# Linear attention, softmax attention and experts of one language-model layer: maxima units moved, small work moved between engines, experts in runs of four

### Which function is being tuned?

```python
h = hash_embedding(x)                      # (2, 2048, 64): two weighted table rows per token
r = layernorm(h)                           # linear attention, 8 heads, causal, no softmax
Omega = einsum('bti,hij,buj->bhtu', r, Q, r) * tril
h = h + einsum('bhtu,hij,buj->bti', Omega, E, r)
z = layernorm(h); n = rmsnorm(z) * ln1_w
q, k, v = rope(n @ wq.T), rope(n @ wk.T), n @ wv.T   # 4 query heads, 2 key heads, 16 wide
z = z + softmax(causal(q @ k.T / 4)) @ v @ wo.T
flat = rmsnorm(z) * ln2_w
weights = top2(softmax(flat @ router_w.T))           # 8 experts, hidden 170
out = sum_e weights[:, e] * ((silu(flat @ w1[e].T) * (flat @ w3[e].T)) @ w2[e].T)
return h + z + out
```

### What was edited?

Nine maxima units (`BESIDE`, and two more behind the last block's masked products) are worked beside linear attention blocks 4 to 7, four more behind it, and the first row of maxima is turned there; eight units fewer precede the softmax steps. The order within a linear block changes on TensorE, VectorE and ScalarE; the sum of squares of the embedding's norm goes from two VectorE instructions to ScalarE's accumulate, the splitting of the row maxima to GpSimd. In softmax attention, copies out of PSUM and the squares go to ScalarE and the spreading of shares to GpSimd. The experts go in runs of four, four and three tiles a block, with eight result tiles for six.

```diff
-        hh_tiles = [pexp[:, 1, s, :] for s in range(NH)] + [pexp[:, 0, s, :] for s in (2, 3)]
+        spent = Vn[:, :, :].rearrange("p n w -> p (n w)")
+        hh_tiles = [pexp[:, 1, s, :] for s in range(NH)] + [pexp[:, 0, s, :] for s in (2, 3)] + [spent[:, s * BLK:(s + 1) * BLK] for s in range(2)]
         HU, SLOTS = RING, len(hh_tiles)
...
-        EARLY = 12
-        FROM_CHUNKS = (2, 4, 6, 8)
+        BESIDE = {4: [(0, 1), (1, 2)], 5: [(2, 3), (3, 4)], 6: [(4, 5), (5, 6)], NBLK - 1: [(6, 7), (7, 8), (8, 9)]}
+        FROM_CHUNKS = (9, U_END[0], 13, 15)
...
+            done, out = FROM_CHUNKS[-1], []
             for g in range(len(STEPS)):
...
-                give(u, u % 2 if u < FROM_CHUNKS[2] else u % 4 if u < U_END[0] else (3, 4, 5)[u % 3])
+                give(u, 4 if u < FROM_CHUNKS[0] else u % 2 if u < FROM_CHUNKS[2] else 2 + u % 2)
...
+            if not last_steps(i):
+                put("y_squares", i, act=product + 1)
             return product + 1
 
         def put_x(i, summed):
             put("x_norm", i, pool=summed)
             turned = free_step(summed + 3)
             put("x_turn", i, pe=turned)
-            put("x_turned", i, dve=turned + 1)
             product = free_step(turned + 2)
             put("x_product", i, pe=product)
-            put("x_keep", i, dve=product + 1)
+            if last_steps(i):
+                put("x_turned", i, dve=turned + 1)
+                put("x_keep", i, dve=product + 1)
+            else:
+                put("x_turn", i, act=turned)
...
+        RUNS = [[n * NKT + j for j in run] for n in range(NBLK) for run in ((0, 1, 2, 3), (4, 5, 6, 7), (8, 9, 10))]
+        for i in (BPS, BPS + 1):
+            put("spread", i, pool=shares_known)
+            g = free_step(shares_known + 3)
...
+        FINISH_AT = 7
         TILE_EVENTS = {e: [[] for _ in range(NBLK * NKT)] for e in ("pe", "act", "dve", "pool")}
...
+        ends = [run[-1] for run in RUNS]
+        after = ends.index(25)
+        beside("top_logits", 2, dve=ends[after])
+        beside("top_exp", 2, act=ends[after])
         for d, name in enumerate(TOP_TWO):
-            beside(name, 2, dve=17 + 3 * d)
-        for i, spread_at, turn_at in ((4, 11, 15), (5, 15, 21), (6, 38, 41), (7, 43, 46)):
-            beside("spread", i, dve=spread_at)
-            beside("turn", i, pe=turn_at, act=turn_at)
+            beside(name, 2, dve=ends[after + 1 + d])
+        after += len(TOP_TWO)
+        for i, d in ((6, 1), (7, 3)):
+            beside("spread", i, dve=ends[after + d])
+            beside("turn", i, pe=ends[after + d + 1], act=ends[after + d + 1])
         for n in range(1, NBLK):
             beside("finish", n - 1, pe=n * NKT + FINISH_AT, dve=n * NKT + FINISH_AT)
 
...
+            def row(j):
+
+                pool.wait_ge(mneg_ok, at(j))
+                wait(pool, mt_ps, at(j - 1))
+                nc.gpsimd.tensor_copy(m3[:, 0, :], mneg[:, 0, :])
+                pool.drain()
+                tt(mneg[:, 1, :], mneg[:, 0, :], m3[:, 0, :], ALU.subtract)
+                tt(m3[:, 1, :], mneg[:, 0, :], m3[:, 0, :], ALU.subtract)
+                pool.drain()
+                tt(m3[:, 2, :], mneg[:, 1, :], m3[:, 1, :], ALU.subtract).then_inc(m3_ok, 1)
+                pool.drain()
+
+            def spread_shares(i):
+                pool.wait_ge(top_ok, at(i // BPS))
+                wait(pool, shares_ps, at(i - 2))
+                nc.gpsimd.tensor_copy(spread[i % 2].rearrange("p t (e k) -> p t e k", e=NE), bcast(tr[:, places(i), :], PER)).then_inc(spread_ok, 1)
+
...
+            def embed_squares(n):
+                act.wait_ge(mean_r, at(n))
+                for t in range(TPB):
+                    last = a.activation(squares[:, t, :], h_all[:, n * TPB + t, :], ACT.Square, scale=float(C), bias=st[:, 0, t:t + 1],
+                                        accum_out=st[:, 1, t:t + 1])
+                last.then_inc(var_r, 1)
...
                     post_squares(n - 1)
                     post_roots(n - 1)
+                queries(n, 1)
+                g_copy(n, 0)
+                if n:
                     h_turned(n - 1)
-                g_copy(n, 0)
+                if n + 1 < NBLK:
+                    embed_squares(n + 1)
                 if n:
                     v_copy(n - 1)
                 if n + 1 < NBLK:
                     root_embed(n + 1)
+                if n > 1:
+                    middle(n - 2)
                 g_copy(n, 1)
                 if n + 1 < NBLK:
                     turned(n + 1)
                 if n == 0:
                     scale_experts()
+            row(0, 5)
             high(NBLK - 2)
             outputs(NBLK - 1)
             middle(NBLK - 2)
             post_squares(NBLK - 1)
...
+            def y_squares(i):
+                act.wait_ge(wo_ok, at(i))
+                for t in range(TPB):
+                    tile = BLOCKS[i] * TPB + t
+                    last = a.activation(squares[:, t, :], x_all[:, tile, :], ACT.Square, accum_out=var2[:, tile:tile + 1])
+                last.then_inc(var2_ok, 1)
...
-            def mean_square(x):
-
-                v.tensor_tensor(sq[:, :, :], x, x, ALU.mult)
-                dve.drain()
-                v.tensor_reduce(st[:, 1, :], sq[:, :, :], AX, ALU.add).then_inc(var_r, 1)
-                dve.drain()
...
+                v.tensor_reduce(st[:, 0, :], h0, AX, ALU.add, negate=True).then_inc(mean_r, 1)
                 dve.drain()
                 center(xp, h0, 0)
-                mean_square(xp)
...
+                    wait(dve, m3_ok, at(j - 1))
                     if k:
-                        v.tensor_reduce(mneg[:, 0, :], mxc[:, :, :, 0:k + 1].rearrange("p h i c -> p (h i) c"), AX, ALU.max, negate=True)
+                        v.tensor_reduce(mneg[:, 0, :], mxc[:, :, :, 0:k + 1].rearrange("p h i c -> p (h i) c"), AX, ALU.max, negate=True).then_inc(mneg_ok, 1)
                     else:
-                        v.tensor_scalar(mneg[:, 0, :], mxc[:, :, :, 0].rearrange("p h i -> p (h i)"), -1.0, None, ALU.mult)
+                        v.tensor_scalar(mneg[:, 0, :], mxc[:, :, :, 0].rearrange("p h i -> p (h i)"), -1.0, None, ALU.mult).then_inc(mneg_ok, 1)
                     dve.drain()
 
-                    wait(dve, mt_ps, at(j - 1))
-                    v.tensor_copy(m3[:, 0, :], mneg[:, 0, :])
-                    dve.drain()
-                    v.tensor_tensor(mneg[:, 1, :], mneg[:, 0, :], m3[:, 0, :], ALU.subtract)
-                    v.tensor_tensor(m3[:, 1, :], mneg[:, 0, :], m3[:, 0, :], ALU.subtract)
-                    dve.drain()
-                    v.tensor_tensor(m3[:, 2, :], mneg[:, 1, :], m3[:, 1, :], ALU.subtract).then_inc(m3_ok, 1)
-                    dve.drain()
+            def units_beside(n, k):
+
+                stands = BESIDE.get(n, [])
+                if k < len(stands):
+                    maxima(*stands[k])
 
             prep_embed(0)
             prep_norm(0)
             for n in range(NBLK):
                 states(n)
-                if n > 1:
-                    rest_of_high(n - 2)
                 if n:
                     post_add(n - 1)
                     post_mean(n - 1)
+                if n > 1:
+                    rest_of_high(n - 2)
+                units_beside(n, 0)
+                omega_mask(n, 0)
+                if n:
                     post_center(n - 1)
-                omega_mask(n, 0)
+                    post_input(n - 1)
+                units_beside(n, 1)
+                if n + 1 < NBLK:
+                    prep_embed(n + 1)
+                omega_mask(n, 1)
+                units_beside(n, 2)
+                if n:
+                    post_rows(n - 1)
+                if n + 1 < NBLK:
+                    prep_norm(n + 1)
+                else:
+                    maxima(FROM_CHUNKS[0], FROM_CHUNKS[1])
                 if n > 1:
                     rest_of_middle(n - 2)
                 if n:
-                    post_input(n - 1)
-                omega_mask(n, 1)
-                if n + 1 < NBLK:
-                    prep_embed(n + 1)
-                    prep_norm(n + 1)
-                else:
-                    maxima(0, FROM_CHUNKS[0])
-                if n:
                     post_rotate(n - 1)
-            maxima(FROM_CHUNKS[0], FROM_CHUNKS[2])
+            maxima(FROM_CHUNKS[1], FROM_CHUNKS[3])
             post_add(NBLK - 1)
             post_mean(NBLK - 1)
-
-
-            maxima(FROM_CHUNKS[2], FROM_CHUNKS[3])
-            maxima(FROM_CHUNKS[3], U_END[0])
-            maxima(U_END[0], U_END[0] + EARLY)
...
-                v.tensor_reduce(var2[:, tiles(i)], sq[:, :, :], AX, ALU.add).then_inc(var2_ok, 1)
-                dve.drain()
+                if last_steps(i):
+                    v.tensor_tensor(sq[:, :, :], x, x, ALU.mult)
+                    dve.drain()
+                    v.tensor_reduce(var2[:, tiles(i)], sq[:, :, :], AX, ALU.add).then_inc(var2_ok, 1)
+                    dve.drain()
...
```

(160 more changed lines are left out.)

17 lines of the change are left out of this document (5 added, 12 removed).

### What does the profiler show before the change?

One profiled execution on the slowest core, in us unless ns is written; L12 is line 12 of the kernel. 1 busy time (PEld: TensorE's weight loads), 2 busy tenths in 40 slices (PEclk: granted clock), 3 DMA queues, 4 the chain that ended last, 5 costly groups with the idle time before them and its releaser, 6 DMA issues.

```text
span 583.4 us, 10760 instructions
## 1 busy us (share of the span) xinstructions
PE 516.8 (89%) x3656; PEld 224.9 (39%) x3656; DVE 414.6 (71%) x815; ACT 305.2 (52%) x625; POOL 244.1 (42%) x251
## 2 busy tenths in 40 slices
PE   0079999998968898999999989999999999999997
PEld 0055555555534353435344334333233333333332
DVE  6556888888769888798988999872208588645543
ACT  2035556445432564557556756667984644444442
POOL 6775777770031002022120020020208778887885
PEclk9999999999987998999999999999999999999999
DMA  3410233332220000001000000000000000000000
GB/s 59 119 19 13 69 102 88 107 105 65 75 90 17 3 1 2 2 1 47 17 3 2 1 1 1 2 2 2 0 2 2 0 10 9 11 9 10 10 1 18
DMA packets 18429, 15.97 MB, mean 27 GB/s; under 512 B 9800, under 2 KB 14664, under 8 KB 18376
## 3 DMA queue, kind: packets, MB, share of 16 engines
q1 hardware_dynamic: 14896, 13.05, 8.0%
q0 software_dynamic: 3072, 2.14, 2.3%
q10 hardware_dynamic: 408, 0.10, 0.1%
HBM read 11.77 MB, written 3.41 MB: 26 GB/s over the span
## 4 chain that ended last, share of the span: by engine, by line
PE 62%; DVE 17%; POOL 6%; issue 6%; ACT 4%; DVEq 3%; DMA 1%; POOLq 0%; ACTq 0%; SPq 0%
PE ps L1495 10%; PE ps L1374 10%; PE ps L1287 9%; PE ps L1359 8%; DVE mxc L954 7%; PE ps L1510 5%; POOL pexp L574 4%; PE ps L1186 3%; PE ps L1244 2%; PE ps L1235 2%; DVE pexp L885 2%; PE ps L1163 2%; PE ps L1174 2%; PE ps L1203 1%; PE ps L1210 1%
## 5 line engine op out<-in xcount | busy, mean ns | idle before, releaser
L733 ACT ACTIVATE pexp<-ps 128x512 f32<-128x512 f32 (+3 forms) x320 | 155.9, 536 | 91.4 <-PE ps L1359 46.1
L954 DVE TENSOR_REDUCE mxc<-ps 128x1 f32<-128x512 f32 (+2 forms) x280 | 172.0, 670 | 25.3 <-PE ps L1287 11.4
L1287 PE MATMUL ps<-Ks,Qs 96*128 96x512 bf16 (+3 forms) x320 | 107.1, 365 | 13.4 <-DVE mxc L954 12.5
L1359 PE MATMUL ps<-Qs,Ks 99*128 99x512 bf16 (+3 forms) x320 | 105.5, 353 | 0.5 <-ACT pexp L733 0.2
L1151 DVE TENSOR_TENSOR emb<-pexp,ps 128x512 f32<-128x512 f32 x88 | 59.8, 687 | 60.6 <-ACT pexp L751 50.3
L1495 PE MATMUL ps<-products,w 64*128 64x512 f32 x352 | 90.2, 622 | 0.5 <-DVE emb L1151 0.4
L751 ACT ACTIVATE pexp<-ps 128x512 f32<-128x512 f32 x88 | 52.4, 597 | 69.6 <-PE ps L1495 64.9
L516 POOL TENSOR_SCALAR var<-var 128x4 f32<-128x4 f32 x8 | 1.6, 204 | 203.7 <-DVE var L1027 203.7
L1374 PE MATMUL ps<-pexp,Vn 128*32 128x512 f32 (+3 forms) x640 | 75.5, 544 | 2.2 <-ACT hT L691 1.3
L484 POOL DMA_INDIRECT emb<-table,rows x64 | 63.0, 984 | 19.5 <-issue 19.5
L574 POOL TENSOR_TENSOR pexp<-emb,rp 128x512 f32<-128x512 f32 x44 | 57.2, 1325 | 32.2 <-DVE emb L1151 32.0
(11 more groups left out here) (194 smaller groups left out, 624.9 us busy)
## 6 DMA issues: line engine op xcount, KB each, us to landing
Qs<-qk_parts SPq DMA_DIRECT2D x48, 64.0 KB
qk_parts<-qkp SPq DMA_DIRECT2D x8, 288.0 KB, 2.5
csb<-cos SPq DMA_DIRECT2D x8, 192.0 KB, 2.7
csb<-sin SPq DMA_DIRECT2D x8, 192.0 KB, 2.9
Ks<-qk_parts SPq DMA_DIRECT2D x48, 32.0 KB
emb<-table,rows POOLq DMA_INDIRECT x64
out<-fin SPq DMA_DIRECT2D x8, 128.0 KB, 1.9
w<-w SPq DMA_DIRECT2D x2, 352.0 KB, 5.2
```

What stands on the lines that cost most here:

```text
L733: a.activation(pexp[:, g % 2, h, off:], score_bank(g, h)[:, off:], ACT.Exp, scale=float(HD) ** -0.5).then_inc(exp_ok, 1)
L954: v.tensor_reduce(mxc[:, h:h + together, t, c], unit_bank(u)[:, 0:together * w].rearrange("p (h s) -> p h s", s=w), AX, ALU.max).then_inc( ...
L1287: last_mm = mm(dst, Qs[0:KSC, BLOCKS[j], h + i, t * P:(t + 1) * P], Ks[0:KSC, batch_blocks(j) + c, (h + i) // 2, 0:w], start=True, stop=(c ...
L1359: last = mm(dst[:, off:], Ks[:, batch_blocks(i) + s // TPB, h // 2, s % TPB * P:(s % TPB + 1) * P], Qs[:, BLOCKS[i], h, off:], start=True, ...
```

### How long did it take before?

| | |
|---|---|
| median of 3 runs | 586.12 us (584.63 to 590.41) |
| the profiled execution | 585.15 us, span 583.4 us, mean granted clock 0.985 |
| TensorE (PE) busy | 516.8 us, 89% |
| VectorE (DVE) busy | 414.6 us, 71% |
| ScalarE (ACT) busy | 305.2 us, 52% |
| GpSimd (POOL) busy | 244.1 us, 42% |
| chain that ended last, by engine | PE 62%, DVE 17%, POOL 6%, issue 6%, ACT 4% |

### What did the forecast say?

TensorE was taken to bound the kernel nearly everywhere. Maxima move 10, linear attention 2, experts 5 and VectorE's freed work 1 made 18 us, with 2 more for the clock: 566 us, range 555 to 580.

### Faster or slower?

Run time went down by 2.8%.

The changed kernel takes 569.99 us (568.3 to 572.64, 4 runs) against 585.4 us of the kernel before on the same chip: ratio 0.9723, 95% interval 0.9654 to 0.9793 (the ratio is taken over all executions, and need not be that of the two medians). Its profiled execution took 568.83 us, with a span of 566.8 us and a mean granted clock of 0.985, which is also that of the kernel before.

What follows compares the result with a forecast made beforehand.

Steps and rivals of the forecast that it cites:

- VectorE's freed work in softmax is off TensorE's path: 1 us: Softmax steps: small work taken off VectorE was claimed not to hold TensorE, so it brings only 1 us.
- The passage to the first scores: From 160 to 195 us: should lose 15 us, with scores starting soon after the last linear block.
- The eight units left to the softmax steps: Softmax attention: units at about 0.45 us of TensorE each, 4 us that cost in full.
- Linear attention: Linear attention: ScalarE squares and new order may return 3 us of idle time; the added units take one back.
- The experts: Expert stage: fewer alternations bring 7 us, of which GpSimd may hold back 2; 5 us in the sum.
- The alternations: Experts: runs of four take away some 20 to 24 switches between gates and downs, 7 us.
- The 12 us of stalls for GpSimd: Experts, part of the strongest slower case: GpSimd and three result slots stall bursts of four gates 0.5 us a run.
- The clock: Granted clock: 2 us more regained, on top of the 18 us from the other terms.
- the one taken back in linear attention: Linear attention: 1 us of the 3 us returned idle time, taken back by the added maxima units.

### Why the prediction came out right in its sum and wrong in its parts

**What made the kernel faster.** The main cause is the small work that left VectorE in the softmax steps. Given to the kernel before alone, it took the time from 584.5 to 572.75 us (ratio 0.9807); taken back from the changed kernel, it left only 0.9948. TensorE's maxima products (280 in all) each need a bank that VectorE has to reduce first, 0.67 us a reduction, and copies, squares, share spreading and row splitting stood in VectorE's queue between the reductions. In the softmax steps TensorE's waits for the reductions fell from 11.2 to 3.4 us, its idle time from 15.6 to 7.7.

**The step that failed most: "VectorE's freed work in softmax is off TensorE's path: 1 us".** Taken back from the changed kernel, this work cost the stage 10.8 us; moved alone in the kernel before, it brought 12.5, of which 1.7 are a drop of the clock that went with it. The prediction had 13.6 us of idle TensorE in the stage, and did not ask what TensorE waited for in them. The waits of that stage in the kernel before answer it: 11.2 of its 15.6 idle us are TensorE's maxima products waiting for VectorE's reductions. VectorE was busy 197.7 us of the stage's 257.4, and 53 of 60 in its middle, so it was not full and still late.

**The passage to the first scores.** Taking nine maxima units out of it and leaving eight to the softmax steps was forecast to shorten it by 15 us, at 4 us each for the linear and the softmax stage. It lost 5.2. Of the missing 10, 6.1 hang on one wait that moved from VectorE to GpSimd: GpSimd's first drain after the gathers takes 5 us, which no TensorE wait showed before, and it now stood between the row maxima and TensorE, which waited 4.5 us and then ran 3.4 us at half the clock. Before, the same product waited 3.1 us for VectorE, which did the splitting. With one more drain right behind the gathers the passage took 19.3 us and the kernel 563.76 (ratio 0.9647). The other 3.7 us stay open. The nine units placed beside linear attention did little: with none there, the kernel took 572.18 us, its ratio within the changed kernel's interval; without the drain's wait this was not run. The eight units left to the softmax steps cost 5.1 us where 4 were forecast (250.0 against 244.9 us with VectorE's small work moved; with it left on VectorE 260.8 against 257.4, and the latter has a drop of the clock worth 1.7 us).

**Linear attention.** Forecast were 3 us returned by the new order and one taken back by the added units; up to its last block the stage grew by 1.3. Both terms were too small. A block without units and without a stall fell from 16.7 to 15.5 us, and with no unit beside them blocks 4 to 6 took 46.9 us against 50.6 before; six units put 4.1 us back, to 51.0. The third part was in no term: VectorE now takes the next block's gathered rows ahead of the second mask, and in block 2 the rows were late: GpSimd's constants and the drain behind them hold the gathers for 5 us. TensorE stalled 3.1 us, its granted clock was 0.5 (the 1.2 GHz level) for 6.8 us from inside the stall on, and block 2 took 20.6 us. With the constants one block later, block 2 took 15.5 us and block 3 had a stall of 5.3 us and the drop.

The Trainium skill's page "TensorE: Matmul & The Clock Gate", section "Why this matters for your kernels", says that gaps in TensorE's work in mid-kernel bring the throttle back. The trace agrees: the drop at 72 us follows the start of the 3.1 us stall, and when the stall moved to block 3 the drop moved with it, to 90 us. So long a gap is not needed, though: in the kernel without units beside linear attention the clock fell at 162.8 us, in a passage whose waits until then were 0.5 us and less.

**The experts.** Fewer alternations between gate and down products were forecast to bring 7 us, of which waits for GpSimd would take 2; the 5 us measured 5.3 between the two traces and 5.1 with the experts worked in twos again and all else as changed (147.8 against 142.7 us). The alternations were right: TensorE's busy time fell by 7.3 us, and 2.2 came back as waits. But these were for VectorE's product (4.4 us in all, 2.0 with the twos), and the longest, 2.2 us, goes back to ScalarE, which took the router's exponentials and a table load of 1.3 us ahead of its next Silu. The 12 us of stalls for GpSimd that the prediction feared did not come.

The Trainium skill's page "TensorEngine Tiling (Array Packing)", section "Key Properties", says that a change of tiling mode drains TensorE. Gates contract over 64 rows and downs over 128, and the trace is in line with it, though it does not show the drain itself: in the changed kernel four gate tiles in a row held TensorE for 3.67 us until its next kind of product (440.42 to 444.09) and one alone for 1.06 (502.86 to 503.92), so each further tile takes 0.87 us and a change some 0.2 more.

**The clock.** Two us were forecast as regained; none were. Up to the last products, half-clock stretches cost 8.5 us in both profiles, and the mean is 0.985 in both: the change took one drop out of the softmax steps and halved the one in the passage, 1.7 us each, and made one of 3.4 us in block 2.

**The sum** of 566 us lay 4 us from the 569.99 measured, and that was luck: the softmax stage came out 10 us better than forecast, and this nearly filled what the passage (10 us), linear attention (3) and the clock (2) fell short by. One slip stands in the sum itself: 15 us less 4 for the softmax steps is 11 and not 10, unless the one taken back in linear attention is counted there and then again.

### What carries over to other kernels?

When TensorE's products need a bank that another engine has just read, that engine's other work can be on TensorE's path long before it is full (here at 77% busy): price what is taken off it by TensorE's waits for it in that stage, not by its own idle time. When work is brought forward, look at what its new engine still has pending, as a drain or a late gather that cost nothing in its old place can hold the whole chain in the new one (here 6.1 us).

### What did the runs show of the hardware?

- GpSimd's first drain after its gathers took about 5 us, though the last gather had been issued long before (5.11 us in the kernel before, 36 us after that gather; 5.06 in the changed kernel, 29 us after it). The three GpSimd operations ahead of it in the kernel before ran without it, so it stands with the drain. A drain put right behind the gathers left 0.16 us at the later place. A drain in the midst of the gathers held the next gather for 3.8 to 4.7 us. What it waits for was not shown.
- A stall of TensorE of 3.1 us in an otherwise busy stream came with 6.8 us at a granted clock of 0.5, and the block's busy time was 17.1 us for 15.0: 2.1 us on top of the stall.
- From the 65th score product to the first gate product the changed kernel and the four variants with the same softmax steps took 187.86 to 187.88 us, while the passage before them varied from 19.3 to 30.9 us.
